# Four score banks and a new instruction order in the head of a 32-head cross attention

**Profile.** The page is one execution under the profiler, slowest core; times in us unless marked ns, Lnnn a source line. Parts: engine busy times, 40 slices in busy tenths (PEclk is TensorE's granted clock), DMA queues, the critical chain, the costliest instruction groups (busy, mean ns, idle before and its releaser), DMA issues. The chain is left out here.

```text
span 786.3 us, 13300 instructions
## 1 busy us (share of the span) xinstructions
PE 689.4 (88%) x4778; PEld 449.3 (57%) x4778; DVE 561.0 (71%) x1085; ACT 432.5 (55%) x896; POOL 196.8 (25%) x296
## 2 busy tenths in 40 slices
PE   5999989999999999999847469999868888889997
PEld 3555567566666756666433244666623444368886
DVE  5578678686868768686669973566568999475665
ACT  4557743635536373553649666455356999633222
POOL 2413001303032130303224514131022111352450
PEclk9999998999999999999978789999957999959999
DMA  4725432212112120210132205230020334403201
GB/s 124 190 66 163 132 102 61 75 23 66 47 43 51 52 76 19 71 45 7 28 119 33 75 8 148 79 99 3 2 61 6 72 82 106 120 2 109 78 29 54
DMA packets 55698, 53.59 MB, mean 68 GB/s; under 512 B 15526, under 2 KB 46310, under 8 KB 55526
## 3 DMA queue, kind: packets, MB, share of 16 engines
q1 hardware_dynamic: 54718, 52.27, 24.4%
q10 hardware_dynamic: 916, 0.47, 0.2%
HBM read 26.84 MB, written 2.04 MB: 37 GB/s over the span
## 5 line engine op out<-in xcount | busy, mean ns | idle before, releaser
L427 DVE TENSOR_REDUCE a_nm<-ps 128x2 f32<-128x512 f32 (+1 forms) x112 | 75.3, 688 | 28.2 <-PE ps L723 19.4
L2511 DVE TENSOR_REDUCE x_nm<-ps 128x2 f32<-128x512 f32 x128 | 80.0, 684 | 14.0 <-PE ps L2658 11.0
L1533 PE MATMUL ps<-m_xp,m_mp 128*128 128x512 f32 x288 | 77.4, 406 | 0.2 <-DVE m_wr L1236 0.2
L2594 ACT ACTIVATE x_pt<-ps 128x1024 f32<-128x1024 f32 x64 | 63.9, 1023 | 7.6 <-PE ps L2689 7.4
L1408 ACT ACTIVATE m_junk<-ps,m_nm 128x256 bf16<-128x256 f32 x128 | 58.6, 484 | 12.5 <-DVE m_nm L1253 12.5
L1200 POOL TENSOR_SCALAR fw<-fw,finv 128x256 f32<-128x256 f32 x24 | 11.6, 482 | 212.5 <-PE ps L1612 212.5
L2658 PE MATMUL ps<-kx,a_qs 48*128 48x256 bf16 x256 | 44.9, 297 | 19.3 <-DVE x_nm L2511 11.4
L1533 PEld LDWEIGHTS ps<-m_xp,m_mp 128*128 128x128 f32 x288 | 52.2, 193 | 14.7 <-issue 4.8
L3110 PE MATMUL ps<-x_xp,x_wp 128*128 128x512 f32 x216 | 54.8, 405 | 0.0
L1216 DVE TENSOR_TENSOR m_qcs<-ps,mw_tab 64x512 f32<-64x512 f32 x64 | 44.1, 688 | 7.6 <-PE ps L1533 6.1
L1223 DVE TENSOR_TENSOR m_qcs<-ps,mw_tab 128x512 f32<-128x512 f32 x64 | 41.2, 685 | 7.5 <-PE ps L1533 7.2
(11 more groups left out here) (304 smaller groups left out, 1660.3 us busy)
## 6 DMA issues: line engine op xcount, KB each, us to landing
a_qs<-a_parts SPq DMA_DIRECT2D x48, 128.0 KB
a_ks<-a_parts SPq DMA_DIRECT2D x48, 128.0 KB
m_q<-m_qs SPq DMA_DIRECT2D x32, 128.0 KB
x_gb<-scr_g SPq DMA_DIRECT2D x8, 512.0 KB, 3.7
fw<-in_f_w SPq DMA_DIRECT2D x12, 256.0 KB
a_qs<-a_ks SPq DMA_DIRECT2D x46, 64.0 KB
mw_wq<-in_m_wq SPq DMA_DIRECT2D x8, 256.0 KB, 2.9
mw_wo<-in_m_wo SPq DMA_DIRECT2D x8, 256.0 KB, 2.9
```

What stands on the lines that cost most here:

```text
L427: dve.tensor_reduce(dst, src, AX.X, ALU.max, negate=True).then_inc(mx_done.sem, 1)
L1533: mm = pe.matmul(c.ps[:, QB_BANKS[k], :], mp[:, p % 2, w, dt, tile * P:(tile + 1) * P], xp[:, x, dt, half_cols(half)], start=((dt, w, x) = ...
L2511: dve.tensor_reduce(nm[:, n % ITEMS, QT * u:QT * u + QT], c.ps[:, score_bank(n, u), :].rearrange("p (t k) -> p t k", t=QT), AX.X, ALU.max, ...
L2594: act.activation(pt[:, n % 2, kt, :], c.ps[:, 2 + 2 * kt:4 + 2 * kt, :].rearrange("p b n -> p (b n)"), ACT.Exp, scale=SCALE).then_inc(exp_ ...
```

**Old kernel.**

- median of 3 runs: 788.89 us (788.4 to 789.37)
- profiled execution, its own time: 788.12 us
- its span in the profile: 786.3 us
- mean granted TensorE clock: 0.941
- TensorE matmul busy: 689.4 us (88% of the span)
- VectorE busy: 561.0 us (71%)
- ScalarE busy: 432.5 us (55%)
- GpSimd busy: 196.8 us (25%)
- score matmuls (L2658): 256, 44.9 us busy, 19.3 us idle before them
- their maxima (L2511): 128, 80.0 us busy, 14.0 us idle before them

**Reference program.**

```python
def _L1_xattn_ref(q, k, v):
    B, S, E = (2, 256, 256)
    QH, KVH = (32, 8)
    D = E // QH
    G = QH // KVH
    ...
    b, s, _ = q.shape
    qh = q.reshape(b, s, KVH, G, D).transpose(0, 2, 3, 1, 4)
    kh = k.reshape(b, s, KVH, D).transpose(0, 2, 1, 3)
    vh = v.reshape(b, s, KVH, D).transpose(0, 2, 1, 3)
    scale = 1.0 / jnp.sqrt(jnp.float32(D))
    scores = jnp.einsum('bkgsd,bktd->bkgst', qh, kh) * scale
    attn = jax.nn.softmax(scores, axis=-1) / DROPOUT
    out = jnp.einsum('bkgst,bktd->bkgsd', attn, vh)
    return out.transpose(0, 3, 1, 2, 4).reshape(b, s, E)
...
    x = x + _L1_xattn_ref(_layernorm(x, axis=-1), ctx_512, ctx_512)
```

**Modification.** Twelve score units (items 0 to 2) go round over banks 0 to 3 instead of 0 and 1; a unit above 3 waits for the maxima three units back (then one back, once the old pair of banks is in use again). Since banks 2 and 3 now hold scores, the first transposed scores of item 0 wait for the twelfth maximum. TensorE's order in the head, ahead of the unchanged rest, is now: turning 0, scores of item 0, turning 1, all four scores of item 1, turning 2, maxima transpose 0, all four scores of item 2, maxima transpose 1, two scores of item 3, transposed scores (first half) of item 0, turning 3, the other two scores of item 3, maxima transpose 2, the second half. ScalarE's order follows it. VectorE's and GpSimd's orders stay.

```diff
+    WIDE_RING = 12
...
             i = 4 * n + u
+            if i < WIDE_RING:
+                return i % 4
             return i % 2 if n < LAG else (0, 1, 7)[(i - 4 * LAG) % 3]
...
                 normalised(5)
-                max_rows(0)
                 high(1)
                 normalised(6)
                 normalised(7)
+                max_rows(0)
                 middle(1)
+                high(2)
                 max_rows(1)
+                middle(2)
                 exponentials(0, 0)
-                high(2)
-                middle(2)
                 max_rows(2)
+                high(3)
                 exponentials(0, 1)
-                high(3)
                 middle(3)
                 max_rows(3)
...
-                    elif i > 1:
+                    elif i >= WIDE_RING + 2:
                         pe.wait_ge(mx_done.sem, mx_done.at(i - 1))
+                    elif i > 3:
+                        pe.wait_ge(mx_done.sem, mx_done.at(i - 3))
...
                     elif kt:
                         pe.wait_ge(rest_done.sem, rest_done.at(2))
+                    else:
+                        pe.wait_ge(mx_done.sem, mx_done.at(WIDE_RING))
...
                 turn(0)
                 for u in range(4):
                     scores(0, u)
-                scores(1, 0)
-                scores(1, 1)
+                turn(1)
+                for u in range(4):
+                    scores(1, u)
+                turn(2)
                 max_transpose(0)
-                turn(1)
-                scores(1, 2)
-                scores(1, 3)
-                scores(2, 0)
-                scores(2, 1)
+                for u in range(4):
+                    scores(2, u)
                 max_transpose(1)
-                scores_t(0, 0)
-                turn(2)
-                scores(2, 2)
-                scores(2, 3)
                 scores(3, 0)
                 scores(3, 1)
-                max_transpose(2)
-                scores_t(0, 1)
+                scores_t(0, 0)
                 turn(3)
                 scores(3, 2)
                 scores(3, 3)
+                max_transpose(2)
+                scores_t(0, 1)
                 scores(4, 0)
                 scores(4, 1)
                 max_transpose(3)
```

**Forecast.** VectorE was taken to set the pace in head and loop; its three head stalls, 4.95 us, less 1.1 us coming back, gave about 3.9 us net gain: 784.9 us predicted, range 782.6 to 787.4.

**Outcome.** Run time stayed within half a per cent, down by 0.4%.

| | before | after |
|---|---|---|
| median of 13 runs | 788.89 us | 785.99 us |
| lowest to highest | 787.00 to 793.04 us | 783.55 to 789.86 us |
| ratio of times | | 0.996, 95% interval 0.9945 to 0.9975 |
| profiled execution, its own time | 788.12 us | 786.51 us |
| its span | 786.3 us | 784.7 us |

The account below looks back on a forecast made before the run.

Parts of the forecast that it names:

- the gain reaches the end: Head and loop: VectorE sets the pace to the last item, so whatever it saves in the head reaches the end.
- the loop's maxima run almost without a break: Loop: once item 4 is through, VectorE's maxima run almost without a break to the last item, forty in 25.89 us.
- the feared loss in a later stage: Behind the stage: a later stage meets its own clock fall at a worse moment; part of the 790.5 us case.
- what comes back late in the head: Late head: new VectorE waiting around item 0's transposed scores, 1.1 us, taken off the 4.95 us of stalls.
- 0.7 behind the first transposed scores and turning 3: Late head: 1.03 + 1.11 + about 0.5 us on TensorE against about 1.97 us of VectorE work, some 0.7 us waiting.
- 0.4 behind the second half: Late head: the second half of the transposed scores costs VectorE another 0.4 us in the same way.
- the first two stalls were to vanish: Head: with four banks and two or four more scores ahead of each block, VectorE's 1.22 and 1.87 us stalls vanish.
- its adverse case: Clock back much later than loop start, 2.5 us more per item for two items, or later-stage loss: 790.5 us; slower 0.05.
- a denser TensorE might bring the clock back earlier: Head and seam: denser TensorE work could restore full clock earlier and also save VectorE's 1.33 us seam wait.
- a clock that keeps its old moment: Loop start: with the clock returning when it did before, the loop begins at half speed, giving back about 2 us.

**Why the prediction was right in direction and range, and a third too high in its sum.**

The kernel went from 788.89 to 785.99 us, ratio 0.996 (0.9945 to 0.9975); 784.9 us and a range of 782.6 to 787.4 had been forecast. In the following, "the stage" is the span from its first score to its last maximum: 93.39 us before, 90.46 after.

**Main cause of the gain: four banks and the new order together halve VectorE's stalls in the head.** VectorE stood for 1.22, 1.87 and 1.86 us before, 4.95 us together, each time since TensorE had a maxima transpose and a turning, the last two times transposed scores too, between one pair of scores and the next. With the change this is 2.50 us. Neither part does it alone. The kernel before with four banks alone (for items 0 and 1) kept stalls of 1.42, 1.87 and 1.87 us and shortened the stage by 0.17 us; the new orders with two banks alone shortened it by 0.93 us; both by 2.93 us. By the distance from first score to the loop's start these are 0.21, 0.71 and 2.67 us, and by the times neither part's ratio to before (0.9997 and 0.9993) is apart from 1. With the banks alone TensorE still has only two scores between the blocks, and what it saves it spends on 1.00 and 0.75 us of waiting for GpSimd's split of the maxima. With the order alone the scores ahead of each block still start only as VectorE frees one of two banks. The Trainium skill, on the page Perfetto Trace Analysis, section Matmuls, says that independent matmul groups should rotate through different PSUM banks so that evacuation overlaps the next group. Here that paid only with an order that has scores to put into them: 0.17 us without, 2.0 us with it (92.46 to 90.46).

**Right: the gain reaches the end.** The loop is paced by VectorE (forty maxima in 25.86 us, 25.89 before), so a shorter head moves its last maximum. The head gave 2.67 us at the loop's start (19.77 to 17.10 us from the first score) and 2.93 at the last maximum. The 0.26 us between the two are luck as far as the runs show: VectorE's stalls inside the loop fell from 2.00 to 1.58 us and the wait at the seam of head and loop (ahead of item 6, whose scores are the loop's second) rose by 0.10 us, and over the profiles of all seven kernels the loop behind the seam took anything from 68.70 to 69.47 us. The forecast said that the loop's maxima run almost without a break, which left those stalls out, and with the high part of sequence 3 put ahead on ScalarE a head 1.24 us shorter moved the last maximum by only 0.43 us. The stages behind took 115.7 us before and 115.9 after, so the feared loss in a later stage did not come.

**Wrong in size: what comes back late in the head.** The step was put at 1.1 us: 0.7 behind the first transposed scores and turning 3, 0.4 behind the second half. It measured 2.50 us, in three pieces.

- 0.98 us instead of 0.7 behind the transposed scores and turning 3. The mechanism was right as far as the trace shows: 1.01 + 1.12 us and a score stand in TensorE's order against a remainder and two maxima.
- 1.14 us instead of 0.4, and of another kind. It was taken for TensorE's doing, but VectorE waited for the high part of sequence 3 on ScalarE. That was ready to run once turning 3 was over (589.7 us) and ScalarE's exponentials too. It began at 592.11, because it stood behind the copy of item 2's transposed maxima and its DMA issue, which themselves waited for TensorE. With the high part alone put ahead, the wait vanished and the head fell from 17.10 to 15.86 us. Nothing of the 0.4 us forecast behind the second half stood there then: a remainder and eight maxima ran without a stall. The Trainium skill, on the page TensorE: Matmul & The Clock Gate, section Architectural detail: the array is 16× 32×32, not 1× 128×128, calls ScalarE's and VectorE's queues strict FIFO; this trace agrees, with 2.4 us between ready and begun. The forecast had named ScalarE's order nowhere in its sum.
- 0.38 us that it had not listed at all, since the first two stalls were to vanish: turning 1 now stands ahead of item 1's first score. This wait is TensorE at half clock. Where 128-row dummy matmuls ahead of the head kept the clock full up to 590.8 us, it was gone.

**Left out: some 0.2 us in the other direction in the head.** With two banks each score waits for a maximum, and each maximum then for its score: the first six took 4.07 us before and 3.68 us with four banks and nothing else changed. In the changed kernel four take 2.48 us, and in the kernel with the new order and two banks 2.68. At the loop's start 4.95 - 2.50 = 2.45 us of stalls are saved and 2.67 us were measured, which leaves 0.22 us to it.

**The sum again.** The terms gave 4.95 - 1.1 = 3.85 us. With 1.40 us more coming back, 0.22 us for scores that lie ready, 0.10 us lost at the seam and 0.42 us less of stalls in the loop it is 2.99 us, against 2.93 measured. The forecast's own figures are off by a little: its sum gives 785.0 us, not 784.9, and its adverse case, two items of 2.5 us each, 790.0 us, not 790.5.

**The clock: no gift, and a loss of 0.1 us.** It was thought that a denser TensorE might bring the clock back earlier and save the 1.33 us at the seam. TensorE was denser, busy 13.50 us of the 14 from 578 to 592 us (12.64 before), and stayed at 0.50, that is 1.2 GHz, throughout. The clock came back 4.3 us after the loop's start (4.1 before) and the seam's wait was 1.43 us. The fear of the other side was a clock that keeps its old moment, so that the loop begins at half speed, at a price of about 2 us. The loop began at half speed before as well. The clock moved with the loop, from 601.1 to 599.8 us. It kept its moment where ScalarE's swap let the loop begin 1.13 us earlier, and there the seam's wait grew by 0.11 us; for a start 2.67 us earlier with the clock at its old moment there is no run. The Trainium skill, on the page TensorE: Matmul & The Clock Gate, section What's actually happening, says that the throttled state is the default and that activity releases the throttle. In this trace those 13.50 us of work, mostly 48-row matmuls, did not release it, and the measurement decides here.

**What stays open.** Whether the 0.98 us wait and the one at the seam would go at full clock: in the only run that kept the clock for part of the head it had fallen before both. Why the swap on ScalarE that shortens the head by 1.24 us gives only 0.43 us at the last maximum: in the loop TensorE waits 1.8 us instead of 1.2 for the DMAs that bring query rows, and VectorE's stalls there grow from 1.58 to 2.39 us. But the kernel before has 1.5 us of the same waits, each kernel was profiled once, and no run tests whether the earlier loop or chance makes the difference.

**What to carry to other kernels.**

A ring of buffers is worth what the instruction order puts into it, and an order is worth what the buffers let run ahead: judge them together, in a test of each alone, before either is dropped. When you sum up what a new order leaves behind, walk through every engine that stands between two waits, in its own order; here the largest new wait (1.14 us) came from a third engine that stood before an instruction it could have run later. Read the gain at the loop's start and again at its end: here the loop alone varied by 0.8 us from profile to profile, as much as some of the effects looked for.

**What the runs showed of the hardware that was not expected.**

- TensorE's clock did not follow its busy time. It stayed at 0.50 from 578 to 592 us with 13.50 of 14 us busy, mostly by 48-row bf16 matmuls. With 48-row dummies it fell at 576 us though the engine was busy from 570 to 576 us without a break; with 128-row f32 dummies it held to 590.8 us, 6.2 us after they ended, and fell in a 0.72 us wait of TensorE among the head's 48-row scores. The two kinds of dummies differ in type, rows, columns and data, so the rows alone are not shown to be the cause.
- The clock's return after the loop's start varied over the profiles of the seven kernels: 3.6, 4.1, 4.3, 4.5, 5.5, 5.5 and 6.0 us, with seam waits of 1.13, 1.33, 1.43, 1.50, 1.54, 1.54 and 1.54 us, and at 6.0 us another 0.33 us behind it.
